# Graph stage of a graph-plus-experts block: single routing steps, new stage order, later fills and weight loads

**Profile.** How to read it: one execution, slowest core, us unless ns; L and a number is a source line. 1 busy time by engine, 2 the same in 40 slices (tenths; PEclk the granted TensorE clock), 3 DMA queues, 4 the chain that set the end, 5 groups by cost and what they waited for, 6 DMA issues and landing times.

```text
span 494.9 us, 15975 instructions
## 1 busy us (share of the span) xinstructions
PE 404.6 (82%) x4179; PEld 329.4 (67%) x4179; DVE 407.1 (82%) x2018; ACT 295.0 (60%) x990; POOL 290.3 (59%) x288
## 2 busy tenths in 40 slices
PE   1287998898888888898888632699999999999990
PEld 1155776566566756566565431599999999999990
DVE  2024899999999999999999877599999999999980
ACT  1154776766667666776665221377666776766760
POOL 4905554686668766686667786055555555555552
PEclk9997999999999999999999655699999999999996
DMA  4783111121112212000000001322222222222000
GB/s 112 201 227 109 46 44 54 37 68 40 61 36 67 66 35 67 25 26 25 13 25 13 24 24 46 81 58 66 57 66 68 69 63 69 62 68 62 21 22 8
DMA packets 43708, 28.83 MB, mean 58 GB/s; under 512 B 7719, under 2 KB 41011, under 8 KB 43616
## 3 DMA queue, kind: packets, MB, share of 16 engines
q1 hardware_dynamic: 38656, 19.09, 14.7%
q0 software_dynamic: 4672, 8.67, 5.4%
q10 hardware_dynamic: 288, 0.00, 0.0%
HBM read 17.07 MB, written 11.85 MB: 58 GB/s over the span
## 4 chain that ended last, share of the span: by engine, by line
PE 32%; DVE 15%; issue 4%; POOL 2%; SPq 1%; DMA 0%; DVEq 0%; POOLq 0%
PE bank L573 14%; PE quad L566 9%; PE bank L566 7%; PE quad L584 2%; DVE held L919 1%; POOL pw L820 1%; DVE yg L988 1%; DVE st L1008 1%; POOL out_dram L858 1%; DVE rows L999 1%; DVE ix L1032 1%; DVE st L967 1%; DVE xs L952 1%; DVE mx L1028 1%; DVE seen_now L1061 0%
## 5 line engine op out<-in xcount | busy, mean ns | idle before, releaser
L858 POOL DMA_INDIRECT out_dram<-ro,goes_to x82 | 88.3, 1077 | 90.5 <-DVE goes_to L1203 86.2
L820 POOL TENSOR_TENSOR pw<-ve,neg_half 128x14 f32<-128x14 f32 x39 | 101.8, 2610 | 5.9 <-POOL ve L813 4.5
L840 POOL DMA_INDIRECT slots<-rows,slot x64 | 64.5, 1008 | 57.3 <-DVE slot L1103 40.1
L573 PE MATMUL bank<-w_sb,hT 128*128 x656 | 86.8, 276 | 0.0
L573 PEld LDWEIGHTS bank<-w_sb,hT 128*128 128x128 f32 x656 | 80.0, 193 | 0.1
L755 ACT ACTIVATE hT<-quad,b_T 128x128 f32<-128x128 f32 x164 | 51.4, 363 | 39.4 <-PE quad L566 38.9
L566 PE MATMUL quad<-xT,w_t 128*128 128x128 f32 x328 | 56.4, 296 | 2.2 <-DVE w_t L1181 1.2
L1181 DVE COPY w_t<-w_sb 128x256 f32 x164 | 41.0, 291 | 13.4 <-issue 12.5
L755 ACT ACTIVATE hT<-bank,b_T 128x128 f32<-128x128 f32 x164 | 51.3, 372 | 0.2 <-PE bank L566 0.2
L566 PE MATMUL bank<-xT,w_t 128*128 128x128 f32 x328 | 51.0, 279 | 0.0
L566 PEld LDWEIGHTS quad<-xT,w_t 128*128 128x128 f32 x328 | 43.7, 194 | 9.9 <-issue 2.2
(11 more groups left out here) (172 smaller groups left out, 1060.0 us busy)
## 6 DMA issues: line engine op xcount, KB each, us to landing
held<-slots SPq DMA_DIRECT2D x82, 68.0 KB, 1.9
xin<-in_x_dram SPq DMA_DIRECT2D x32, 128.0 KB, 2.5
adjin<-in_adj_dram SPq DMA_DIRECT2D x32, 128.0 KB, 2.2
slots<-filler SPq DMA_DIRECT2D x1, 1904.0 KB, 8.4
out_dram<-ro,goes_to POOLq DMA_INDIRECT x82
w_sb<-in_L_ffn_W_dram SPq DMA_DIRECT2D x1, 1024.0 KB, 7.6
slots<-rows,slot POOLq DMA_INDIRECT x64, 2.4
b_bc<-in_L_ffn_b_dram SPq DMA_DIRECT2D x1, 512.0 KB, 5.5
```

What stands on the lines that cost most here:

```text
L573: last = mm(bank[6 + u % 2][:, j * D:(j + 1) * D], hT[:, u % R2, j * KC + c, :], w2f[:, ds(offsets[u][j] + c * D, D)], start=(c == 0), sto ...
L820: gp.tensor_tensor(pw[:, s % PR, :], ve[:, s % VR, :], neg_half[:, :], ALU.pow).then_inc(S["pw"], 1)
L840: gp.indirect_dma_start(out=slots, out_offset=bass.IndirectOffsetOnAxis(ap=slot[:, g:g + 1], axis=0), in_=rows[:, g, :], in_offset=None, b ...
L858: gp.indirect_dma_start(out=out_rows, out_offset=bass.IndirectOffsetOnAxis(ap=goes_to[:, u % RIN, :].bitcast(u32), axis=0), in_=ro[:, u % ...
```

**Starting point.**

| | us |
|---|---|
| median of 3 runs | 496.22 (495.37 to 496.34) |
| profiled execution | 496.73 |
| its span | 494.9 |

**Computes.**

```python
def reference(x, adj, ...):
    # graph layer on layernorm(x), heads H=4, head size 32
    X = heads(lrelu(n @ W_lin + b_lin)); q = heads(lrelu(n @ W_q)); k = heads(lrelu(n @ W_k))
    att = sigmoid(einsum('bhxd,bhyd->bhxy', q, k) * hd ** -0.5)
    adj_h = adj[:, None] * att
    dis = deg ** -0.5                       # deg = sum(adj_h, -1), 0 where deg is 0
    Y = einsum('bhxy,bhyd->bhxd', dis[..., :, None] * adj_h * dis[..., None, :], X)
    x = x + layernorm(Y) * ln_g + ln_b
    # experts on xf = layernorm(x), 8192 nodes, E=8, hidden 256
    probs = softmax(xf @ gate_w + gate_b); top2_vals, top2_idx = top_k(probs, 2)
    for e in range(8):
        out += cw[:, e] * (gelu(xf @ W1[e] + b1[e]) @ W2[e] + b2[e])
    return x + out                          # all float32
```

**Change tried.**

- VectorE's routing functions are cut into single steps, each run once in a batch and put between larger stages; their buffers get four copies instead of two.
- The order of the stages and their lags are new on TensorE, ScalarE, VectorE and GpSimd; `LAST` rises from 15 to 19.
- The PSUM banks are given out anew, and `bank_free` waits for the tenant before.
- The fillers are written at pair 13 instead of 3, and the expert weights are loaded at pairs 16, 18 and 20 instead of 5.
- GpSimd's constants are all made ahead of its first step, and its power instruction covers only the columns in use at a step. The layout of `ve` and `pw` puts the degree columns first.

```diff
-        pRank = bank[0]
-        pRT = bank[1]
         pA = bank[2][:, GD:2 * GD]
-        pYT = bank[3]
-        pNT = pK = bank[4]
-        pXT = pXN = bank[5]
-        pQ = pY = bank[6]
-        pD = pDT = pL = bank[7]
-
+        pQ = bank[0]
+        pYT = bank[1]
+        pRT = pL = bank[3]
+        pK = pY = pRank = bank[4]
+        pXN = pD = bank[5]
+        pXT = bank[6]
+        pNT = pDT = bank[7]
...
-        LAST = 15
+        LAST = 19
...
-        FILL_AT, WEIGHTS_AT = 3, 5
+        FILL_AT, W1_AT, W2_AT, B_AT = 13, 16, 18, 20
...
-                if j == WEIGHTS_AT:
+                if j == W1_AT:
 
                     sp_.dma_start(w1_sb[:, :].rearrange("p (e h) -> p e h", e=E), w1.rearrange("e p h -> p e h")).then_inc(s_w1, 16)
+                if j == W2_AT:
+
                     sp_.dma_start(w2_sb[:, :, :], w2.rearrange("e (c p) d -> p (e c) d", p=P)).then_inc(s_w1, 16)
+                if j == B_AT:
...
+            def bank_free(j, *tenants):
+
+                for ahead, *readers in tenants:
+                    if "own" in readers:
+                        batch_after(pe, "own", last_batch(j + ahead))
+                    elif 0 <= j + ahead < PAIRS:
+                        for name in readers:
+                            after(pe, name, j + ahead)
+                        return
...
             def project_q(j):
 
+                bank_free(j, (-1, "att0"), (-1, "q"))
                 after(pe, "nrmT", j)
-                after(pe, "yv", j - 4)
                 mm(pQ[:, 0:GD], wqc[:, :], flat(nrmT[:, j % 3, :, :]), start=True, stop=True).then_inc(S["Qp"], 1)
...
             def scores(j):
 
+                bank_free(j, (0, "q"), (-1, "att0"))
+                bank_free(j, (-3, "yT"), (-1, "att0"))
+                bank_free(j, (-1, "att1", "ed0"))
+                bank_free(j, (-6, "lgs"), (-6, "rT"), (-1, "att1"))
                 pe.wait_ge(s_adj[j % AR], arrived(j, AR))
-                after(pe, "ed0", j - 1)
-                after(pe, "yT", j - 3)
-                after(pe, "rT", j - 5)
-                batch_after(pe, "own", last_batch(j - 7))
                 for g in range(G):
...
-                run_batch(rank, i - 9)
-                run(project_q, i - 2)
-                run(aggregate, i - 5)
-                run(project_x, i - 3)
-                run(degree_rows, i - 3)
-                run(aggregate_T, i - 5)
-                run(scores, i - 2)
-                run(degree_T, i - 3)
-                run(norm_T, i - 1)
-                run(x_back, i - 4)
-                run(project_k, i - 1)
-                run(residual_T, i - 6)
-                run(logits, i - 7)
+                run(aggregate, i - 7)
+                run(project_q, i - 4)
+                run(norm_T, i - 3)
+                run_batch(rank, i - 13)
+                run(degree_rows, i - 5)
+                run(aggregate_T, i - 7)
+                run(scores, i - 4)
+                run(degree_T, i - 5)
+                run(x_back, i - 6)
+                run(residual_T, i - 9)
+                run(project_x, i - 5)
+                run(project_k, i - 3)
+                run(logits, i - 9)
...
-                run(x_out, i - 7)
-                run(attention_1, i - 6)
-                run(norm_T, i - 5)
-                run(attention_0, i - 6)
-                run_batch(exp_parts, i - 12)
-                run(k_out, i - 5)
-                run(logits_out, i - 11)
-                run(q_out, i - 5)
-                run(aggregate_out, i - 8)
-                run(residual_T, i - 10)
-                run(norm, i - 4)
-                run(degree_out, i - 6)
+                run(residual_T, i - 9)
+                run(norm, i - 2)
+                run(k_out, i - 3)
+                run(logits_out, i - 9)
+                run(aggregate_out, i - 6)
+                run_batch(exp_parts, i - 10)
+                run(q_out, i - 3)
+                run(degree_out, i - 4)
+                run(norm_T, i - 2)
+                run(x_out, i - 5)
+                run(attention_1, i - 3)
+                run(attention_0, i - 3)
...
-            def later_constants():
-                gp.memset(before[:, :], 1.0)
-                gp.memset(ones[:, :], 1.0)
-                gp.memset(b2_bc[:, :], 0.0).then_inc(s_bz, 1)
-                gp.memset(filler[:, :], 0.0)
-                gp.memset(rows[:, :, D:C_NODE], 0.0)
...
+            gp.memset(before[:, :], 1.0)
+            gp.memset(ones[:, :], 1.0)
+            gp.memset(b2_bc[:, :], 0.0).then_inc(s_bz, 1)
+            gp.memset(filler[:, :], 0.0)
...
             def powers(s):
 
+                if s < DEG_LAG:
+                    lo, hi = GH, GH + G
+                elif s < AGG_LAG:
+                    lo, hi = 0, GH + G
+                elif s < RES_LAG:
+                    lo, hi = 0, GH + 2 * G
+                elif s < PAIRS + DEG_LAG:
+                    lo, hi = 0, GH + 3 * G
+                elif s < PAIRS + AGG_LAG:
+                    lo, hi = GH + G, GH + 3 * G
+                else:
+                    lo, hi = GH + 2 * G, GH + 3 * G
+                a, z = (max(lo, GH) - GH) // G, (hi - GH) // G
                 if s < PAIRS:
                     after(pool, "mv1", s)
                 if s >= DEG_LAG:
...
                     after(pool, "mv2", s - AGG_LAG)
                 if s >= RES_LAG:
                     after(pool, "mv3", s - RES_LAG)
-                gp.tensor_tensor(ve[:, s % VR, 0:3 * G].rearrange("p (l g) -> p l g", l=3), mv[:, s % MR, :, :, 1],
-                                 eps_t[:, :].rearrange("p (l g) -> p l g", l=3), ALU.add).then_inc(s_ve, 1)
+                gp.tensor_tensor(ve[:, s % VR, GH + a * G:GH + z * G].rearrange("p (l g) -> p l g", g=G), mv[:, s % MR, a:z, :, 1],
+                                 eps_t[:, a * G:z * G].rearrange("p (l g) -> p l g", g=G), ALU.add).then_inc(s_ve, 1)
                 after(pool, "nrm", s - PR)
                 after(pool, "dis", s - PR - DEG_LAG)
                 after(pool, "res", s - PR - AGG_LAG)
                 after(pool, "node", s - PR - RES_LAG)
                 pool.wait_ge(s_ve, s + 1)
-                gp.tensor_tensor(pw[:, s % PR, :], ve[:, s % VR, :], neg_half[:, :], ALU.pow).then_inc(S["pw"], 1)
+                gp.tensor_tensor(pw[:, s % PR, lo:hi], ve[:, s % VR, lo:hi], neg_half[:, lo:hi], ALU.pow).then_inc(S["pw"], 1)
...
-                run(scatter, i - 15)
-                run(x_plus_b, i - 7)
-                if 0 <= i - 4 < PAIRS + RES_LAG:
-                    powers(i - 4)
-                if i == 4:
-                    later_constants()
+                run(scatter, i - 19)
+                if 0 <= i - 6 < PAIRS + RES_LAG:
+                    powers(i - 6)
+                run(x_plus_b, i - 9)
...
+            def exp_1(m):
+
+                b = m % 4
                 batch_after(dve, "sn", m)
                 v.reciprocal(rn[:, b, :, :], sn[:, b, :, :]).then_inc(R["rn"], 1)
+
+            def exp_2(m):
+
+                b = m % 4
                 batch_after(dve, "sp", m)
                 batch_after(dve, "rn", m)
                 v.tensor_tensor(ez[:, b, :, :], sp[:, b, :, :], rn[:, b, :, :], ALU.mult).then_inc(R["ez"], 1)
+
+            def exp_sum(m):
+
+                b = m % 4
                 batch_after(dve, "ez", m)
                 v.tensor_reduce(es[:, b, :], ez[:, b, :, :], AX.X, ALU.add).then_inc(R["es"], 1)
+
+            def exp_sum_inverse(m):
+
+                b = m % 4
                 batch_after(dve, "es", m)
                 v.reciprocal(er[:, b, :], es[:, b, :]).then_inc(R["er"], 1)
+
+            def weights(m):
+
+                b = m % 4
                 batch_after(dve, "er", m)
                 v.tensor_tensor(w12[:, b, :, :], ez[:, b, :, 0:2], er[:, b, :].unsqueeze(2).to_broadcast([P, B * G, 2]),
                                 ALU.mult).then_inc(R["w12"], 1)
...
-                run(aggregate_mean_var, i - 8)
+                run_batch(exp_sum_inverse, i - 11)
                 run(norm_stats, i)
-                run(degrees, i - 6)
-                run(inverse_root, i - 7)
+                run_batch(exp_1, i - 10)
+                run_batch(weights, i - 11)
+                run_batch(weights_out, i - 12)
+                run_batch(pair_of_experts_2, i - 11)
+                run_batch(to_slot, i - 12)
+                run(scale_y, i - 6)
+                run_batch(weights_apart, i - 11)
+                run(top, i - 9)
+                run(aggregate_stats, i - 6)
+                run(residual, i - 7)
+                run(aggregate_mean_var, i - 6)
+                run(residual_stats, i - 7)
+                run(inverse_root, i - 5)
+                run(degrees, i - 4)
+                run(residual_mean_var, i - 7)
+                run_batch(seen_sum, i - 13)
+                run(norm_mean_var, i)
+                if i == 0:
+                    centre_weights()
+                run(scale_x, i - 5)
```

(158 more changed lines are left out.)

54 lines of the change are left out of this document (27 added, 27 removed).

**Effect.** New time over old: 0.916, so faster.

| | before | after |
|---|---|---|
| median | 496.17 us (495.37 to 496.34) | 454.49 us (453.42 to 455.5) |
| span of the profiled execution | 494.9 us | 453.7 us |

The ratio is 0.916, with a 95% interval of 0.9136 to 0.9183: 41.7 us less.

What follows compares the result with a forecast made beforehand. Up to 301.5 us VectorE was taken to bound the kernel, first by its starved start, then by its own work. Gains of 15 + 14 + 1 = 30 us off 496.2 gave 466 us, range 451 to 482.

Steps and rivals of the forecast that it cites:

- The starved start: 12 to 48 us: fillers and weights stand ahead of the pairs' loads; moving them to pairs 13 to 20 gains 15 us.
- The pace of VectorE: Steady part: spreading some eleven dependent routing links saves 1.3 to 1.7 us a batch, 0.7 to 0.8 us a pair.
- limit: Steady part: TensorE, at 6.5 us a pair, takes over as the limit before all of VectorE's gain is realised.
- The steady term: Steady part of VectorE's work: 0.5 us gained for some 28 pairs, 14 us.
- The tail: Shorter powers end a few waits of 1 to 2 us, longer lags cost some; net 1 us gained.
- The way to a slower kernel: New order and banks add about 1.2 us a pair between TensorE, ScalarE, VectorE: 38 us, 504 us; slower 0.05.

Runs made afterwards that it cites:

- VectorE's joined routing steps: The changed kernel with VectorE's routing steps back to back again in five pieces, one between the edge halves: 523.79 us.

**Why the prediction was right in direction and range, and low in the gain.**

The time forecast was 466 us in a range of 451 to 482; the kernel took 454.5 us, 41.7 us less than before where 30 were forecast.

The main cause of the outcome is that VectorE, which sets the pace until the plan, gets its work earlier and passes it in less time. In the profiles the two halves are about equal: 23.5 us up to the residual of pair 4 of 32 (83.68 to 60.23 us), and 19.6 us from there to pair 28's. For the first half, moving only the fillers and the weights in the old kernel gave 481.9 us, 14.3 less. For the second, also spreading the routing steps between larger stages and running the scatter two steps later gave 472.0 us, 9.9 less again; it took a pair from 7.86 to 7.45 us, half of the way to the 7.04 of the changed kernel. The last 17.5 us, down to 454.5, belong to the rest of the change: new order and lags, banks, and shorter powers. Of these only the powers were measured alone: with all columns back in the new kernel it took 459.9 us, 5.4 more. How order, lags and banks share what remains stays open.

**The starved start: mechanism right, size low.** The prediction took the DMA queue's fillers and weights as the cause and put the gain of the start at 15 us. For late loads alone in the old kernel that was right (14.3 us measured). The term as a whole gave 19.6 us at the first residual and 23.5 us at pair 4. What it left out is that VectorE in the old order took up a pair's edges five steps behind its x and in the new one does so three steps behind (not measured apart), with GpSimd's first four powers at 0.7 instead of 2.6 us (2.0 us at the first residual, when the powers of all columns were put back). It left out TensorE's clock too: until 32.5 us in the kernel before and until 17.6 us after, the same matmuls took twice as long (1.22 us for two where they take 0.60 later), and what that is worth no run shows. With the early loads put back into the new kernel it took 460.6 us, only 6.1 more: the new order tolerates the late x, so each of the two alone brings the first residual from 54.6 to 40.3 or 40.4 us, and both to 34.9.

**The pace of VectorE: links right, limit wrong.** Dependent routing steps start about 0.21 us apart and unlinked ones 0.06 to 0.10. The estimate of 1.3 to 1.7 us a batch is not what its factors give (eleven links at 0.1 to 0.14 us are 1.1 to 1.5), but both come close to what was measured: 1.24 us of routing time and 1.39 us of spacing (15.79 to 14.40 us a batch). The prediction then cut the gain to 0.5 us a pair since TensorE, busy for 36.5 of 40 us, was to take over as the limit. Its 6.5 us of TensorE's work a pair do not follow from that: pairs were 7.9 us apart, so 36.5 of 40 us are 7.2 us a pair, while VectorE's 7.3 us fit. TensorE did not become the limit: VectorE is busy for 39.9 of 40 us after the change, no wait of VectorE shows from 100 to 200 us, and TensorE is at 37.5 of 40. The steady term should have been 0.7 us or more a pair, near 20 us, where 14 stood.

The Trainium skill, page "VectorE: DVE Perf Modes", section "Rules for kernel authors", advises for chained VectorE instructions to mind their count and not their semaphores, and the section "The DRAIN you can't avoid" has a measurement of eight copies that took 13.88 us with a semaphore behind each and 13.88 us with one behind the last. For the short instructions here, of 0.15 to 0.2 us, the traces differ, and they decide: with the same routing instructions, 5.57 us a batch in chains and 4.33 us spread out.

**The tail: a gain forecast, a loss measured.** It was to give 1 us and lost 1.8. From pair 28 to the plan 0.8 us were gained, in which shorter powers are worth 2.5 us; but behind the plan, where the prediction expected nothing, 2.6 us were lost. Of these, 1.5 go by until the first load of the expert stage, which waits for the last scatters: they now start 6.5 instead of 4.7 us behind the plan's first instruction.

**The way to a slower kernel was real.** It was given as an added wait between the engines that eats the gain, at 504 us. The change avoids it, but its neighbours do not: with the routing spread in the old order and the scatter left at its lag the kernel took 516.6 us, and with one chain of nine short instructions put together again in the new kernel 475.9 us, 21.4 more for 0.84 us a batch of added routing time (over 16 batches 13 us; the rest is idle time and larger stages). A range of 451 to 482 us for a new order of some sixty stages was luckier than its argument, which looked at VectorE's work and not at who waits behind each stage.

**What to carry to other kernels.**

On an engine without idle time, short instructions that depend on one another cost twice or three times their share when they follow directly; put independent work between them. Count that gain in full only where the move adds no wait elsewhere: in the changed kernel 1.24 us of routing time gave 1.39 us of spacing, in the old order 1.11 us gave 0.63. After each such move follow the last step of the chain to its consumer: if that sits in an in-order queue ahead of something urgent, give it one or two more steps of lag (472.0 instead of 516.6 us here). And keep bulk transfers that are needed late out of the start, but expect this gain and that of a shallower pipeline to overlap.

**What the runs showed of the hardware that was not expected.**

**Small gaps on TensorE can grow.** Where VectorE's joined routing steps left TensorE idle for about 2 us in 4 to 6 us, the granted clock went to 0.50 (the lower level, 1.2 GHz) for 3.4 us (0.82, 0.50 and 0.83 in three windows of 2 us), and VectorE waited in turn. That the lower clock caused those waits is a reading of the timelines and was not tested alone. Nor does every such gap do it: in the kernel before, TensorE was busy for 1.53 and 1.01 of 2 us from 110 to 114 us, and the clock stayed at 1.00. The three kernels whose clock was 0.83 to 0.91 in every 40 us between 60 and 220 us were the slowest (510 to 524 us). Before and after the change, and with the later scatter, it stayed at 1.00 in these stretches.

**GpSimd's add stretches VectorE's short instructions.** In the changed kernel, GpSimd and VectorE at the same time:

```profile
114.11 0.71 POOL L850 TENSOR_TENSOR xb<-xin,lnb_bc 128x256 f32<-128x256 f32 x1
114.14 0.71 DVE L1080 TENSOR_TENSOR ea<-ix 128x4 f32<-128x4 uint32 x1
```

`ea` lasts 0.15 us elsewhere; here it ends with the add. `dw`, with two SBUF inputs too, takes 0.53 us from 107.94 us on, under the add of 107.72 to 108.44. From 100 to 200 us of the changed kernel five of seven `ea` take 0.71 or 0.72 us and six of seven `dw` 0.53 us; in the kernel before, none of these is stretched, but every second `dis` is (0.28 to 0.30 instead of 0.16 us). An instruction with a PSUM input (`yv` at 107.60, 0.42 us) was not stretched. The Trainium skill, page "SBUF — State Buffer", section "Who interferes with whom", says that a VectorE instruction with two SBUF inputs contends with a GpSimd instruction that reads SBUF. The trace agrees for the add, but not for GpSimd's power instruction, which reads SBUF too: the three `ea` that lie wholly under one took 0.15 to 0.16 us, and the 27 `lgb` 0.16 to 0.17 us as elsewhere. By the starts of the next instructions, `ea` takes 0.56 us a batch where it took 0.08, and `dw` 0.40 where it took 0.16: 0.7 us a batch, lost again out of what the spreading gained.
